# Attention with split projections: maxima turned on VectorE, key differences projected from token differences, q and k split straight from PSUM

## What was changed

- Each block of 512 normalised tokens is turned minus the block before it, by two float32 matmuls into one bank (`turn_xd`), for the last three blocks, and split into two float16 parts (`xd_hi`, `xd_lo`). The key differences are projected from these. The keys of tokens 1024 to 1535 themselves, which the maxima need too, came from the bank of that block; now they are projected once more (`mid_done`), so a pair takes 27 matmuls of 512 columns instead of 24.
- The high parts of q and k are cast by ScalarE from PSUM. The float32 copies of q (two halves) and of k0 are made by VectorE from PSUM, the low parts of the key differences by VectorE from PSUM. The low parts of q and k0 are made by GpSimd from the float32 copies. TensorE waits for banks in parts.
- The maxima are turned by VectorE's 32x32 transpose in float16 (`turn_row`) instead of by TensorE's float32 matmul with the identity and an eviction. Their row is stored by 8 DMAs instead of 2, and the constant shift moves to the bias of the exponential. The maxima of two heads follow one another without the skipped step.

```diff
@@ -37,8 +37,9 @@
 NORM = 2
 RING = 4
 MXH = 2 * T
+SQ = 32
 OFF = 10
-SHIFT = 8.0 * math.log(256.0)
...
@@ -98,8 +100,9 @@
         qscale = sb("qscale", [P, T * D // QB], F32)
         qinv = sb("qinv", [P, T * D // QB], F32)
 
-        mrow = sb("mrow", [T, 2, P], F16)
-        mneg = sb("mneg", [P, 2, T], F32)
+        mneg = sb("mneg", [P, 2, SQ], F16)
+        mrow = sb("mrow", [P, 2, SQ], F16)
+        shift = sb("shift", [P, 1], F32)
...
@@ -160,8 +163,8 @@
         ot_ = C(2 * OB * QW, F16)
         ot = [ot_[:, 2 * b * QW:2 * (b + 1) * QW] for b in range(OB)]
 
-        qf, dkf = [pf_[:, 0:N], ot_.bitcast(F32)], pf_[:, N:2 * N]
-        kf = xn_b[:, 0:N - QW]
+        xd_hi, xd_lo = (pf_[:, h * 3 * QW // 2:(h + 1) * 3 * QW // 2].bitcast(F16) for h in range(2))
+        k0f, qf = pf_[:, 3 * QW:4 * QW], [pf_[:, N:2 * N], ot_.bitcast(F32)]
         s_k = [kb[:, s * QW:(s + 1) * QW] for s in range(2)]
...
@@ -279,13 +286,17 @@
             sp.dma_start(bv_col[:, :], bv).then_inc(o_in, 16)
 
             def store_qk(i, b, row):
+                sp.wait_ge(qk_hi[0], 2 * (i + 1))
+                sp.dma_start(q_hi[row, :], s_hi[0][b]).then_inc(qk_out[0][b], 16)
+                sp.wait_ge(qk_hi[1], 3 * (i + 1))
+                sp.dma_start(dk_hi[row, :], s_hi[1][b]).then_inc(qk_out[1][b], 16)
                 sp.wait_ge(k_cast, i + 1)
                 sp.dma_start(k_mid[row, :], s_k[b]).then_inc(qk_out[1][b], 16)
-                for s, (hi, lo) in enumerate(((q_hi, q_lo), (dk_hi, dk_lo))):
-                    sp.wait_ge(qk_hi[s], i + 1)
-                    sp.dma_start(hi[row, :], s_hi[s][b]).then_inc(qk_out[s][b], 16)
-                    sp.wait_ge(qk_lo[s], CREDIT + i + 1)
-                    sp.dma_start(lo[row, :], s_lo[s][b]).then_inc(qk_out[s][b], 16)
+                sp.wait_ge(qk_lo[1], CREDIT + 2 * (i + 1))
+                sp.wait_ge(k0_lo_done, i + 1)
+                sp.dma_start(dk_lo[row, :], s_lo[1][b]).then_inc(qk_out[1][b], 16)
+                sp.wait_ge(qk_lo[0], CREDIT + 2 * (i + 1))
+                sp.dma_start(q_lo[row, :], s_lo[0][b]).then_inc(qk_out[0][b], 16)
 
             def load_m(row, a):
...
@@ -312,8 +323,9 @@
 
             def store_mrow(a):
                 for row in (0, DK):
-                    sp.dma_start(mb[row:row + 1, a, :].rearrange("o (t p) -> o t p", t=T), mrow[:, a, :]
-                                 ).then_inc(mrow_in[a], 16)
+                    dst = mb[row:row + 1, a, :].rearrange("o (t s p) -> o t s p", t=T, p=SQ)
+                    for s in range(P // SQ):
+                        sp.dma_start(dst[:, :, s, :], mrow[s * SQ:s * SQ + T, a, :]).then_inc(mrow_in[a], 16)
 
             store_qk(0, 0, slice(0, P))
...
@@ -462,11 +475,31 @@
                 if i + 4 < PAIRS:
                     scale_x(0, i + 4)
 
+            def low_q(c, h):
+                i, b = c // 2, c % 2
+                cols = slice(2 * h * QW, 2 * (h + 1) * QW)
+                pool.wait_ge(qf_done, 2 * c + h + 1)
+                pool.wait_ge(qk_hi[0], 2 * c + h + 1)
+                pool.wait_ge(qk_out[0][b], DMA_CREDIT + QK_STORES[0] * i)
+                nc.gpsimd.tensor_tensor(s_lo[0][b][:, cols], qf[b][:, cols], s_hi[0][b][:, cols], ALU.subtract
+                                        ).then_inc(qk_lo[0], 1)
+
+            for c in range(PAIRS):
+                i, b = c // 2, c % 2
+                low_q(c, 0)
+                low_q(c, 1)
+                pool.wait_ge(k0f_done, c + 1)
+                pool.wait_ge(qk_hi[1], 3 * c + 1)
+                pool.wait_ge(qk_out[1][b], DMA_CREDIT + QK_STORES[1] * i)
+                nc.gpsimd.tensor_tensor(s_lo[1][b][:, 0:QW], k0f, s_hi[1][b][:, 0:QW], ALU.subtract
+                                        ).then_inc(k0_lo_done, 1)
+
             pool.wait_ge(vhi_done, 1)
             for b in range(2):
                 pool.wait_ge(qk_out[1][b], DMA_CREDIT + QK_STORES[1] * PAIRS // 2)
             nc.gpsimd.memset(mb[:, :, :], 0.0).then_inc(pads, 1)
             nc.gpsimd.memset(one, 1.0).then_inc(pads, 1)
+            nc.gpsimd.memset(shift[:, :], SHIFT).then_inc(pads, 1)
             pool.wait_ge(bias_added, 1)
 
...
@@ -636,27 +669,31 @@
             low_w(2)
             split_xt(2)
             split_xt(3)
-            four = lambda a: a.rearrange("p (b c) -> p b c", c=QW)
+            for c in range(1, 4):
+                act.wait_ge(xdt_done, c)
+                nc.scalar.activation(xd_hi[:, (c - 1) * QW:c * QW], ps[:, XD_BANK[c], :], ACT.Copy
+                                     ).then_inc(xdhi_done, 1)
+            banks = lambda a: a.rearrange("p (b c) -> p b c", c=QW)
             for c in range(PAIRS):
                 i, b = c // 2, c % 2
-                act.wait_ge(proj_done, 2 * c + 1)
-                if c >= 2:
-                    act.wait_ge(qk_lo[0], CREDIT + c - 1)
-                nc.scalar.activation(four(qf[b]), ps[:, 0:4, :], ACT.Identity,
-                                     scale=1.0 / WS, bias=bqk[:, c:c + 1]).then_inc(qf_done, 1)
-                act.wait_ge(proj_done, 2 * c + 2)
+                bq_, bk_ = bqk[:, c:c + 1], bqk[:, PAIRS + c:PAIRS + c + 1]
+                act.wait_ge(qk_out[0][b], DMA_CREDIT + QK_STORES[0] * i)
+                for h in range(2):
+                    act.wait_ge(proj_done, 5 * c + h + 1)
+                    nc.scalar.activation(banks(s_hi[0][b])[:, 2 * h:2 * h + 2, :], ps[:, 2 * h:2 * h + 2, :], ACT.Identity,
+                                         scale=1.0 / WS, bias=bq_).then_inc(qk_hi[0], 1)
+                act.wait_ge(proj_done, 5 * c + 3)
                 act.wait_ge(qk_out[1][b], DMA_CREDIT + QK_STORES[1] * i)
-                nc.scalar.activation(s_k[b], ps[:, 6, :], ACT.Identity,
-                                     scale=1.0 / WS, bias=bqk[:, PAIRS + c:PAIRS + c + 1]).then_inc(k_cast, 1)
-                if c:
-                    act.wait_ge(dk_done, c)
-                nc.scalar.activation(four(kf), ps[:, 4:7, :], ACT.Copy, scale=1.0 / WS).then_inc(kf_done, 1)
-                act.wait_ge(qk_lo[1], CREDIT + c)
-                nc.scalar.activation(dkf[:, 0:QW], ps[:, 4, :], ACT.Identity,
-                                     scale=1.0 / WS, bias=bqk[:, PAIRS + c:PAIRS + c + 1]).then_inc(k0_done, 1)
-                act.wait_ge(dk_done, c + 1)
-                act.wait_ge(k0_done, c + 1)
-                nc.scalar.activation(s_hi[1][b], dkf, ACT.Copy).then_inc(qk_hi[1], 1)
+                nc.scalar.activation(s_hi[1][b][:, 0:QW], ps[:, 4, :], ACT.Identity, scale=1.0 / WS, bias=bk_
+                                     ).then_inc(qk_hi[1], 1)
+                act.wait_ge(proj_done, 5 * c + 4)
+                nc.scalar.activation(banks(s_hi[1][b])[:, 1:3, :], ps[:, 5:7, :], ACT.Copy, scale=1.0 / WS
+                                     ).then_inc(qk_hi[1], 1)
+                act.wait_ge(proj_done, 5 * c + 5)
+                nc.scalar.activation(banks(s_hi[1][b])[:, 3:4, :], ps[:, 7:8, :], ACT.Copy, scale=1.0 / WS
+                                     ).then_inc(qk_hi[1], 1)
+                act.wait_ge(mid_done, c + 1)
+                nc.scalar.activation(s_k[b], ps[:, 3, :], ACT.Identity, scale=1.0 / WS, bias=bk_).then_inc(k_cast, 1)
 
             def relu(g):
                 act.wait_ge(diff_done, g + 1)
...
@@ -677,10 +714,12 @@
             def exp(s, p):
                 g = PS * p + s
                 act.wait_ge(scores, g + 1)
+                if g == 0:
+                    act.wait_ge(pads, 3)
                 if s >= LEAD:
                     act.wait_ge(pv, CREDIT + g - RING + 1)
                 nc.scalar.activation(pf[:, s % RING, :].rearrange("p (b c) -> p b c", b=2),
-                                     ps[:, 2 * (s % 2):2 * (s % 2) + 2, :], ACT.Exp, scale=DK ** -0.5
+                                     ps[:, 2 * (s % 2):2 * (s % 2) + 2, :], ACT.Exp, scale=DK ** -0.5, bias=shift[:, 0:1]
                                      ).then_inc(exps, 1)
 
...
@@ -930,25 +967,32 @@
                 dve.wait_ge(xhi_done, c + 1)
                 nc.vector.tensor_tensor(xt_lo[:, c * QW:(c + 1) * QW], ps[:, c, :],
                                         xt_hi[:, c * QW:(c + 1) * QW], ALU.subtract).then_inc(xlo_done, 1)
+            for c in range(1, 4):
+                dve.wait_ge(xdhi_done, c)
+                nc.vector.tensor_tensor(xd_lo[:, (c - 1) * QW:c * QW], ps[:, XD_BANK[c], :],
+                                        xd_hi[:, (c - 1) * QW:c * QW], ALU.subtract).then_inc(xdlo_done, 1)
             dve.wait_ge(bias_done, 1)
             nc.vector.tensor_tensor(bo_all[:, :], bo_row[:, :], ps[:, 5, 0:D], ALU.add).then_inc(bias_added, 1)
 
+            banks = lambda a: a.rearrange("p (b c) -> p b c", c=QW)
             for c in range(PAIRS):
                 i, b = c // 2, c % 2
-                dve.wait_ge(kf_done, c + 1)
-                dve.wait_ge(qk_lo[1], CREDIT + c)
```

(199 more changed lines are left out.)

4 lines of the change are left out of this document (2 added, 2 removed).

## The computation

```
x = x + 0.5 * ffn(layernorm(x))
n = layernorm(x)
q, k, v = n @ Wq.T + bq, n @ Wk.T + bk, n @ Wv.T + bv      # 16 heads of 64
att = softmax((q @ k.T) / 8, axis=-1)
x = x + (att @ v) @ Wo.T + bo
x = x + 0.5 * ffn(layernorm(x))
```

## Where the time went without the edit

| | |
|---|---|
| time, median of 3 runs | 1260.61 us (1256.11 to 1260.93) |
| profiled execution | 1260.4 us, span 1258.6 us |
| PE busy | 1131.2 us, 90% of the span |
| DVE busy | 1119.8 us, 89% |
| ACT busy | 982.0 us, 78% |
| POOL busy | 757.6 us, 60% |
| projections of q and k | about 106 to 172 us of the span |
| V projection and first head's maxima | about 172 to 230 us |
| attention loop | about 245 to 1138 us |
| mean granted TensorE clock | 0.97 of full speed |

### Profiler output for the unedited kernel

How to read it: one execution, slowest core, us unless ns; L and a number is a source line. 1 busy time by engine, 2 the same in 40 slices (tenths; PEclk the granted TensorE clock), 3 DMA queues, 4 the chain that set the end, 5 groups by cost and what they waited for, 6 DMA issues and landing times.

```text
span 1258.6 us, 35213 instructions
## 1 busy us (share of the span) xinstructions
PE 1131.2 (90%) x13979; PEld 698.3 (55%) x13979; DVE 1119.8 (89%) x2062; ACT 982.0 (78%) x1308; POOL 757.6 (60%) x885
## 2 busy tenths in 40 slices
PE   1578677699999999999999999999999999998776
PEld 0354222266666666666666666666666666667654
DVE  6887987599999999999999999999999999884786
ACT  2446776598898989898898989888898989667743
POOL 4740021057766777677767776777667776993541
PEclk9899989799999999999999999999999999999987
DMA  4002966705051414415050522315051412000000
GB/s 120 1 1 85 324 259 219 193 2 111 3 111 27 86 26 87 96 18 111 3 111 2 111 63 50 78 35 111 2 111 27 86 43 45 3 2 2 2 13 22
DMA packets 65636, 88.10 MB, mean 70 GB/s; under 512 B 39040, under 2 KB 48192, under 8 KB 65472
## 3 DMA queue, kind: packets, MB, share of 16 engines
q1 hardware_dynamic: 65472, 85.84, 27.8%
HBM read 58.36 MB, written 27.33 MB: 68 GB/s over the span
## 4 chain that ended last, share of the span: by engine, by line
PE 75%; DVE 9%; ACT 6%; POOL 4%; issue 4%; DMA 2%; SPq 0%; ACTq 0%; POOLq 0%; DVEq 0%
PE ps L1266 26%; PE ps L1287 20%; PE ps L1211 11%; PE ps L1291 9%; PE ps L1135 2%; POOL arena L484 1%; ACT arena L665 1%; PE ps L1239 1%; PE ps L1110 1%; DMA dk_lo<-arena 1%; DVE arena L800 1%; DVE arena L992 1%; DVE arena L834 1%; PE ps L1363 1%; ACT arena L572 1%
## 5 line engine op out<-in xcount | busy, mean ns | idle before, releaser
L977 DVE TENSOR_TENSOR arena<-arena 128x768 f16<-128x768 f32 (+1 forms) x512 | 570.8, 1117 | 12.5 <-ACT arena L682 12.5
L682 ACT ACTIVATE arena<-ps 128x1024 f32<-128x1024 f32 x512 | 522.5, 1027 | 43.6 <-PE ps L1266 36.7
L484 POOL TENSOR_TENSOR arena<-arena 128x256 f16<-128x256 f32 (+1 forms) x512 | 345.1, 676 | 294.1 <-ACT arena L682 294.1
L1287 PEld LDWEIGHTS ps<-arena 128*128 128x128 bf16 x4096 | 358.5, 97 | 113.8 <-issue 73.1
L1266 PE MATMUL ps<-arena 64*128 64x512 f16 x3328 | 408.4, 378 | 0.0
L1287 PE MATMUL ps<-arena 128*128 128x129 f16 x4096 | 399.3, 222 | 3.8 <-POOL arena L484 3.3
L958 DVE CUSTOM_DVE_ANT_0 arena<-ps,arena 128x512 f32<-128x512 f32 x512 | 351.8, 687 | 54.3 <-PE ps L1221 49.8
L1291 PE MATMUL ps<-arena 128*128 128x65 f16 x4096 | 388.8, 193 | 0.0
L665 ACT ACTIVATE arena<-ps 128x512 f32<-128x512 f32 x512 | 305.1, 596 | 79.5 <-PE ps L1211 74.9
L1291 PEld LDWEIGHTS ps<-arena 128*128 128x128 f16 x4096 | 362.7, 98 | 0.0
L1266 PEld LDWEIGHTS ps<-arena 64*128 64x128 f16 x3328 | 164.6, 95 | 163.2 <-issue 2.8
(11 more groups left out here) (131 smaller groups left out, 1002.4 us busy)
## 6 DMA issues: line engine op xcount, KB each, us to landing
arena<-q_hi SPq DMA_DIRECT2D x64, 256.0 KB, 5.1
v_all<-arena SPq DMA_DIRECT2D x16, 516.0 KB, 2.7
arena<-v_all SPq DMA_DIRECT2D x16, 516.0 KB, 9.7
arena<-dk_hi SPq DMA_DIRECT2D x32, 256.0 KB, 4.1
arena<-q_lo SPq DMA_DIRECT2D x32, 256.0 KB, 6.1
arena<-dk_lo SPq DMA_DIRECT2D x32, 256.0 KB, 6.8
q_hi<-arena SPq DMA_DIRECT2D x8, 512.0 KB, 2.6
q_lo<-arena SPq DMA_DIRECT2D x8, 512.0 KB, 2.6
```

The lines of the kernel that those rows point to most:

```text
L484: nc.gpsimd.tensor_tensor(pl[:, r, 0:n], pf[:, r, 0:n], pf[:, r, 0:n].bitcast(BF16)[:, 1::2], ALU.subtract).then_inc(split_p, 1)
L682: nc.scalar.activation(pf[:, s % RING, :].rearrange("p (b c) -> p b c", b=2), ps[:, 2 * (s % 2):2 * (s % 2) + 2, :], ACT.Exp, scale=DK ** -0.5
L977: nc.vector.tensor_tensor(pl[:, r, n:2 * QW], pf[:, r, n:2 * QW], pf[:, r, n:2 * QW].bitcast(BF16)[:, 1::2], ALU.subtract).then_inc(split_ ...
L1287: nc.tensor.matmul(o, pf[:, r, cols].bitcast(BF16)[:, 1::2], vt, start=(k == 0 and i == 0 and q % 2 == 0), stop=False, skip_group_check=True)
```

## Measured

The kernel now needs 1.4% less time.

The changed kernel takes 1239.29 us in the median (1237.21 to 1243.19), against 1258.36 us before (1255.77 to 1260.93) in the same comparison: a ratio of 0.9857, with a 95% interval of 0.9835 to 0.9879. That is 18 to 19 us faster. 13.4 us were forecast, from 1260.61 us to 1247 us, with a range of 1240 to 1255 us. The measured median lies 0.7 us under the lower end; by the ratio, which leaves out that the kernel before was itself 2.3 us faster in this comparison, 1260.61 us become 1242.6 us, which lies inside.

A forecast was written before the change was run, and what follows sets the result against it. VectorE was taken to bound the projections and TensorE the attention loop. Gains of 8 + 5.4 + 0.5 - 0.5 = 13.4 us gave 1247 us, 8 times in 10 between 1240 and 1255 us.

The forecast's parts named there:

- the price of a turn: Attention loop: each turn of the maxima costs TensorE 0.32 us plus a 0.04 us drain; fifteen turns, 5.4 us gained.
- TensorE has no idle time in the loop: Attention loop: TensorE is never idle and runs at full clock, so all 5.4 us of the turns lie on the path.
- the projection stage is bound by VectorE before: Projections of q and k: VectorE sets the pace with 7.55 us of work per pair of heads.
- the new pace: Projections after the change: about 6.1 us per pair, from VectorE 4.7, GpSimd 5.3, TensorE 5.8 and stores 6.3 us.
- 60.4 us for eight equal pairs: Projection stage before the change: eight pairs at 7.55 us of VectorE's work each.
- The stage as a whole: Projection stage: 49 us for eight pairs after the change, 11.5 us less.
- The new float32 matmuls: Ahead of the first pair: 24 matmuls of two passes each for the token differences, costing 5.5 us.
- The 1 us forecast for the last split of the differences: Ahead of the projections: the last split of the token differences holds the first keys up by 1 us.
- The handover to the V stage: End of the projections: about 3 us shorter, as no 2048-wide cast and difference end it.
- Ahead of the loop: Everything before the attention loop, projections, new matmuls and handover together: 8 us gained net.
- The two terms of 0.5 us for the first row of maxima: Start of the attention loop: the first turn gains 0.5 us; the first head's eight small stores take 0.5 us back.
- the way to the other side: Projections: GpSimd slowed, stores queue, pace stays 7.6 us; new matmuls and later maxima add 8 us: 1264 us; no separate chance.

## Afterwards

### Why the prediction was right in its direction, and which terms were off

**The main cause is the order of the steps in the attention loop, and the prediction did not have it.** Of the 18 to 19 us, 14.5 us were gained between the first and the last exponential, where the prediction had 5.4 us. The old order skipped the matmuls for one tile's maxima at each turn of the maxima and caught them up in the next two steps; the new order skips nothing. The prediction priced a turn by TensorE's own float32 matmul, 0.36 us, fifteen times. A turn had cost 1.16 us: 16 exponentials took 28.77 us with a turn and 27.61 us without, and 27.61 us in both cases after the change. With the old order put back and VectorE's transpose kept, a turn cost 0.73 us and the loop 9.1 us more; with a float32 matmul put back and the new order kept, a turn cost 0.43 us and the loop 5.9 us more. The two sum to the whole. The step that failed is the price of a turn, read from one gap. The prediction looked at the time from the turn to the next matmul and did not follow the step after it, where the skipped maxima are caught up: three pairs of matmuls within 2.3 us, the later two behind a ReLU that has to empty their one PSUM bank. Beyond the usual spacing, the gaps between TensorE's starts there lose 0.73 us. The prediction also said that TensorE has no idle time in the loop; its busy time does read so, 851.9 of 855 us, but it hides most of these gaps. Comparing the spacing of 16 exponentials with and without a turn would have given the 1.16 us. The mechanism was named rightly, that TensorE bounds the loop and the turn lies on its path; its size was 0.36 us instead of 0.43 us for the matmul, and the 0.73 us of the order were missing.

**That the projection stage is bound by VectorE before was right, and the new pace was right where nothing held it.** Pairs took 7.52 to 7.53 us in steady running before, against 7.55 us of VectorE's work, and were forecast to take 6.1 us; pairs that waited for no store took 5.94 to 6.05 us, which is TensorE with 27 matmuls at 0.22 us. VectorE took 5.1 us per pair (4.7 us forecast) and GpSimd 5.4 us (5.3 us forecast). The prediction's 60.4 us for eight equal pairs before was too simple: the first took 5.2 us and another 10.0 us, which nearly cancels, and the last one took 11.3 us up to the first V matmul.

**The stage as a whole was mis-sized.** Forecast were 49 us for eight pairs instead of 60.4 us, 11.5 us less. From the first projection to the first V matmul it was 64.4 us before and 59.1 us after, 5.3 us less, because pairs in the middle took 7.4, 11.8 and 8.2 us. The prediction had counted the bytes of the stores, 2.23 MB per pair, and spoke of loads in between, but gave no time to the fact that ten loads for the first two heads stand in the same queue behind the second pair's stores and take 6.4 us of it. With these loads put behind all stores, the stage took 51.1 us. With nearly a quarter of the stores' bytes taken away, the pair of 11.8 us still took 11.0 us. So the position of the loads is the larger cause of the excess, and the stores' bytes a smaller one: seven pairs took 9.7 us more than 5.94 us each would make; without the loads in the middle 8.1 us of that went, with fewer bytes 2.9 us. The time given back could not be kept: the maxima need those loads, and with late loads the kernel was 4.8 us slower.

**The new float32 matmuls cost what was forecast**, 5.4 us against 5.5 us: 24 matmuls, two records each, from 111.3 to 116.7 us. One record of 128 columns thus took 0.112 us. (By the rate that the prediction named, 1.9 us for 16, the 48 records make 5.7 us and not 5.5 us.) The 1 us forecast for the last split of the differences did not appear: the first pair took 5.94 us like the next ones. The Trainium skill says, in "FP8 and Floating Point Precision", section "TensorE Precision Notes", that true float32 is four passes through the array. The trace agrees: the 0.223 us of one matmul of 128 columns are near the 0.215 us that four times as many columns take in float16.

**The handover to the V stage gained more than the 3 us forecast.** From the last pair's first matmul to the first V matmul it was 11.3 us before and 7.9 us after, and from the first V matmul to the end of the first head's maxima another 5.9 us less. The first of these gains lies within the 5.3 us of the stage. The first three V tiles took 12.3 us before and 8.5 us after, where a tile takes 3.1 us in steady running. Before, VectorE worked on the last pair for another 5.6 us after the first V matmul, and TensorE ran at a granted clock of 0.57 from 170 to 182 us, against 1.00 from 175 to 187 us after. With the old projections and the new loop the three tiles took 12.3 us as well, though the clock was 0.73 from 175 to 187 us, so VectorE's remaining work seems to be the larger share; it was not tried by itself.

**Ahead of the loop the sum came to 5.3 us** (5.4 - 5.3 - 5.9 + 0.6, before rounding), against 8 us forecast, and the loop to 14.5 us, against 5.4 us. The first term was 2.7 us too large and the second 9.1 us too small, which makes 6.4 us; by the measured times the gain is 5 to 6 us above the forecast. That the forecast came as near as it did is in part luck, as the two errors have opposite signs. The two terms of 0.5 us for the first row of maxima, one each way, cannot be told apart in the traces, which show 0.6 us more from that row to the first exponential. The loop part of the change alone, on the old projections, took 1245.7 us, 12.9 us less than the kernel before; the projections are worth about 6 us more.

Of the way to the other side that the prediction named, a pace that stays at 7.6 us because GpSimd is slowed and the stores queue up, one half did not happen: GpSimd's subtraction of 1024 elements took 2.13 us beside VectorE's work, as in the trace before. The stores did queue up, for three pairs.

### What to carry to other kernels

Price a recurring event by the spacing of a regular marker on the path (here 16 exponentials) with and without it, not by the instruction that is being removed: the skipped step that makes room for an event and the catching up behind it can cost more than the event. Where a stage gets a faster pace, list what else stands in its DMA queue, loads of the next stage above all, since a double buffer did not carry it over a hold of 6.4 us, about one round. A faster stage is worth what its successor doesn't wait for, so moving such a load late can lose more than it frees.

### What the runs showed of the hardware that was not expected

Moving the constant into the exponential's bias made every exponential of 128x1024 longer: 1025 ns in the median before, 1116 ns with the bias read from SBUF, 91 ns more in each of 512. In the projections an eviction of the same width took 1027 ns without such a bias and 1112 ns with one. The Trainium skill has this on its page "ScalarE: Activation LUTs", section "What ACT_TABLE_LOAD costs": each per-partition pointer operand adds about 93 ns. The traces agree. It is 47 us of ScalarE's time and cost nothing here, since 27.61 us for 16 exponentials without a turn stand before and after alike, but it uses up room: ScalarE is now busy for 81% of the span instead of 78%.

The turn itself is cheap on VectorE: the transpose of 128x32 in float16 took 0.20 us, where the eviction that it replaces took 0.27 us.
